# An attention kernel's output bias: added to the residual by GpSimd instead of by a matmul per image

## What was changed

The fp16 product and its two operands are gone. In the setup a matmul of a row of ones with the bias row spreads it over 128 partitions in PSUM, and DVE copies that into a tile `bo_all` of 128 by 512. In the loop GpSimd adds `bo_all` to an image's `resid` in place, in stage 1, after the `vm` copies of that turn; DVE's `add` also waits for it. GpSimd waits for all group-norm transposes before its loop, since they read the same `resid`.

```diff
+        plus = sb("plus", [1, P])
+        bo_all = sb("bo_all", [P, TOK])
-        bo_hl = sb("bo_hl", [64, TOK], F16)
-        inv16 = sb("inv16", [64, P], F16)
@@ gpsimd
+            pool.wait_ge(s.bias_done, 1)
+            pool.wait_ge(s.gT_psum, B)
...
+            def biased(k, ring, u):
+
+                r = resid[:, 2 * k + u, :]
+                g.tensor_tensor(r, r, bo_all[:], ALU.add).then_inc(s.biased, 1)
+
-            pipelined(pool, PAIRS, 4, 6, [(2, values, 0), (2, values, 1)])
+            pipelined(pool, PAIRS, 4, 6, [(2, values, 0), (2, values, 1), (1, biased, 0), (1, biased, 1)])
@@ tensor
             pe.wait_ge(s.setup_v, BROW_STEP)
+            t.matmul(ps[:, 7, 0:C], plus[:], brow[:], start=True, stop=True).then_inc(s.setup_pe, 1)
+            pe.wait_ge(s.bias_done, 1)
...
-                t.matmul(bank_xy, inv16[:], bo_hl[:], start=True, stop=False)
                 for j in range(TILES):
-                    last = t.matmul(bank_xy[:, j * P:(j + 1) * P], ot32[:, u, j * P:(j + 1) * P], w_f[:, 3, :], start=False, stop=j == TILES - 1)
+                    last = t.matmul(bank_xy[:, j * P:(j + 1) * P], ot32[:, u, j * P:(j + 1) * P], w_f[:, 3, :], start=True, stop=True)
@@ vector
-            step(v.memset(bo_hl[:], 0.0))
-            step(v.memset(inv16[:], 1.0 / WS))
+            step(v.memset(plus[:], 1.0))
...
-            step(v.tensor_scalar(brow[:], brow[:], WS, None, ALU.mult))
-            row = brow[:].rearrange("p (o c) -> p o c", o=1).to_broadcast([1, TILES, C])
-            hi, lo = (bo_hl[r:r + 1, :].rearrange("p (o c) -> p o c", o=TILES) for r in (0, 32))
-            step(v.tensor_copy(hi, row))
-            step(v.tensor_copy(lo, row))
-            step(v.tensor_tensor(brow[:], brow[:], bo_hl[0:1, 0:C], ALU.subtract))
-            step(v.tensor_copy(lo, row))
+            dve.wait_ge(s.setup_pe, 4)
+            v.tensor_copy(bo_all[:].rearrange("p (j c) -> p j c", j=TILES),
+                          ps[:, 7, 0:C].rearrange("p (o c) -> p o c", o=1).to_broadcast([P, TILES, C])).then_inc(s.bias_done, 1)
...
                 need(dve, s.y_psum, e + 1)
+                need(dve, s.biased, e + 1)
```

More of the change, by code:

```diff
@@ L29 @@
 GN_EPS, LN_EPS, ATT_EPS = 1e-5, 1e-5, 1e-6
-TABLE_STEP, BROW_STEP = 18, 20
+TABLE_STEP, BROW_STEP = 17, 19
 FIRST = (slice(0, 4), slice(4, B))
@@ L210, in agent_attention @@
             consts_in weights_in masks_in coal_in emb_in r0_in r1_in r2_in r3_in r4_in r5_in r6_in r7_in x0_in x1_in
-            setup_v spread_psum spread_done half_set setup_pe gT_psum gst_done gvar_done gsum_done gmean_psum rstd_done
+            setup_v bias_done biased spread_psum spread_done half_set setup_pe gT_psum gst_done gvar_done gsum_done gmean_psum rstd_done
             xT_psum xi_done q_psum k_psum v_psum q0_done q1_done km_done v32_done vm_done
```

## The computation

```python
x = x + L0_conv(_gn(x), ...)       # x: (32, 16, 32, 128) float32, 32 images of 512 tokens, 128 channels
t = _to_tokens(x)
t = t + L1_attn(_ln_t(t), ...)     # linear attention
t = t + L1_ffn(_ln_t(t), ...)      # top-2 mixture of 8 experts

def L0_conv(x, coalition, masks, ..., Wo, bo):
    xi = x.transpose(0, 2, 1, 3).reshape(b * t, n_a, e) + emb_W[coalition]
    q, k, v = (proj(Wq, bq), proj(Wk, bk), proj(Wv, bv))     # 8 heads of 16
    scores = jnp.einsum('bhqd,bhkd->bhqk', q, k) / sqrt(16)  # 16 agents attend to each other
    attn = jax.nn.softmax(masked, axis=-1)                   # under 5 masks, averaged
    out = jnp.einsum('sbhqk,bhkd->bhqd', attn, v) / 5        # then back to (b * t, n_a, e)
    out = jnp.einsum('bae,ef->baf', out, Wo) + bo
```

## Baseline

| what | value |
|---|---|
| profiled execution | 1129.39 us, span 1127.6 us |
| busy, whole span | PE 972.8 (86%), DVE 835.6 (74%), ACT 668.5 (59%), POOL 550.3 (49%) |
| busy in 240 to 280 us (in the loop) | PE 40.00, DVE 31.09, ACT 26.71, POOL 24.01 of 40; granted clock 1.00 |
| busy in 340 to 360 us (the pipeline drains) | PE 15.38, DVE 14.32, ACT 5.85, POOL 16.42 of 20 |
| `vm`, first copy (L256), POOL | 1043 ns each, x32 |
| `vm`, other copies (L258), POOL | 1568 ns each, x96 |
| residual add (L606), DVE | 692 ns median, x32 |
| bias product (L475), PE | 387 ns median, x32, first at 95.0 us, last at 368.8 us |

### One profiled run, no edit

How to read it: one execution, slowest core, us unless ns; L and a number is a source line. 1 busy time by engine, 2 the same in 40 slices (tenths; PEclk the granted TensorE clock), 3 DMA queues, 4 the chain that set the end, 5 groups by cost and what they waited for, 6 DMA issues and landing times. The chain is left out here.

```text
span 1127.6 us, 39936 instructions
## 1 busy us (share of the span) xinstructions
PE 972.8 (86%) x14086; PEld 825.6 (73%) x14086; DVE 835.6 (74%) x2058; ACT 668.5 (59%) x1348; POOL 550.3 (49%) x588
## 2 busy tenths in 40 slices
PE   4799999899997689788888886249999999999996
PEld 3478777788776345576766765249999999999995
DVE  4687777677776334778888888428888888888885
ACT  1176756566573325777676674137777676767763
POOL 0327474565647621455655655504444444444444
PEclk9899999999999777889999998559999999999998
DMA  9011010111100300112122122557766667666660
GB/s 331 20 40 40 22 32 29 31 31 31 35 20 3 112 19 19 39 51 65 59 67 68 58 65 73 89 147 268 253 237 238 239 241 251 240 239 242 236 226 33
DMA packets 87697, 127.95 MB, mean 113 GB/s; under 512 B 12436, under 2 KB 53555, under 8 KB 87533
## 3 DMA queue, kind: packets, MB, share of 16 engines
q1 hardware_dynamic: 75116, 107.08, 28.0%
q0 software_dynamic: 9120, 17.15, 4.8%
q10 hardware_dynamic: 3298, 1.37, 0.8%
HBM read 31.61 MB, written 20.91 MB: 47 GB/s over the span
## 5 line engine op out<-in xcount | busy, mean ns | idle before, releaser
L1353 POOL DMA_INDIRECT out<-e_y,e_xg x156 | 155.8, 999 | 66.7 <-issue 66.7
L258 POOL TENSOR_SCALAR vm<-v,early 128x512 f32<-128x512 f32 x96 | 148.9, 1568 | 0.0
L824 POOL DMA_INDIRECT rows<-m_rows,m_place x128 | 126.1, 985 | 40.1 <-issue 40.1
L1408 PE MATMUL e_ps<-e_xt,weights 128*128 128x128 f16 x624 | 137.7, 221 | 8.3 <-DMA e_fed<-weights 4.2
L1410 PE MATMUL e_ps<-e_xt,weights 128*128 128x128 f16 x624 | 137.8, 221 | 0.0
L1409 PE MATMUL e_ps<-e_xt,weights 128*128 128x128 f16 x624 | 137.5, 220 | 0.0
L1408 PE MATMUL e_ps<-e_xt,e_fed 128*128 128x128 f16 x624 | 137.5, 220 | 0.0
L1409 PE MATMUL e_ps<-e_xt,e_fed 128*128 128x128 f16 x624 | 137.4, 220 | 0.0
L1410 PE MATMUL e_ps<-e_xt,e_fed 128*128 128x128 f16 x624 | 137.4, 220 | 0.0
L1498 DVE SCALAR_TENSOR_TENSOR e_hid_hl<-e_hid,e_hid_hl 128x512 f16<-128x512 f32 x156 | 108.1, 693 | 17.2 <-ACT e_hid_hl L1471 16.6
L1492 DVE SCALAR_TENSOR_TENSOR e_hid<-e_ps,e_act 128x512 f32<-128x512 f32 x156 | 106.9, 685 | 10.7 <-PE e_ps L1410 9.4
(11 more groups left out here) (262 smaller groups left out, 3082.3 us busy)
## 6 DMA issues: line engine op xcount, KB each, us to landing
e_fed<-weights SPq DMA_DIRECT2D x156, 416.0 KB
e_xg<-rows SPq DMA_DIRECT2D x156, 66.5 KB, 2.3
resid<-in_x SPq DMA_DIRECT2D x8, 1024.0 KB, 14.3
xb<-in_x SPq DMA_DIRECT2D x32, 256.0 KB, 2.6
m_rows<-resid SPq DMA_DIRECT2D x32, 256.0 KB, 2.8
out<-e_y,e_xg POOLq DMA_INDIRECT x156, 3.1
m_w_f<-in_L_ffn_gate_up_proj SPq DMA_DIRECT2D x1, 2048.0 KB, 8.4
rows<-m_rows,m_place POOLq DMA_INDIRECT x128, 2.4
```

The source lines that it names most:

```text
L258: ins = g.tensor_scalar(vm[:, u, :, n, :], full, pair_of[:, n:n + 1], None, ALU.mult)
L824: g.indirect_dma_start(rows_dram, bass.IndirectOffsetOnAxis(ap=place[:, slot, j:j + 1], axis=0), rows[:, slot, j, :], None).then_inc(s.row ...
L1353: nc.gpsimd.indirect_dma_start(out_rows, bass.IndirectOffsetOnAxis(ap=who, axis=0), y[:, slot, i, :], None, bounds_check=B * TOK - 1, oob_ ...
L1408: t.matmul(o, hi, x2[0], start=True, stop=False)
```

## On the chip

Faster: a run takes 0.97% less time than it did.

The kernel after takes 1119.55 us (median of four runs, 1117.59 to 1120.04) against 1131.03 us for the kernel before on the same chip (four runs). The ratio is 0.9903, with a 95% interval of 0.988 to 0.9927: 11.5 us, or 1%, faster.

A forecast was written before the change was run, and what follows sets the result against it. PE was taken to set the loop's pace. From 1130.2 us, 9.6 us for 30 products and 0.5 us for the setup were taken off, giving 1120.1 us, stated as 1120.4 us; range 1117.5 to 1124.0 us.

The forecast's parts named there:

- The product's price, 0.32 us an image: In PE's order in the loop: removing the bias product gives 0.32 us an image, 0.64 us a turn, 9.6 us for 30.
- The setup, half a microsecond gained: Ahead of the group statistics: a short sum, matmul and copy replace the 2.23 us before the statistics, gaining about 0.5 us.
- GpSimd's adds cost nothing: In the loop: two adds a turn, about 1.04 us each, fit GpSimd's 7.5 us wait for PE, leaving some 5 us.
- The rival forecast of a slower kernel: GpSimd's add slows DVE or ACT, or paces the loop and lengthens the drain: some 1133 us; chance of slower 0.04.
- The drain: After the loop: the last two adds fit 3.58 us of idle time; two products beside GpSimd's `vm` chain save nothing.
- DVE keeps up: In the loop: DVE's add, reciprocal, add chain has about half a microsecond spare a turn; the shorter y step takes 0.32 us.

## Review

### Why the prediction was right, and where its terms were off

The main cause of the measured outcome is the bias product's place in PE's own order. PE is busy for all of the loop, so what is taken from its order comes off every turn of two images: 18.71 to 18.81 us before, 17.87 to 17.98 us after. With the product alone put back, and all else of the change kept, the kernel took 1124.9 us against 1125.33 us for the kernel before, and a turn was 18.8 us again. The forecast of 1120.4 us (measured: 1119.55 us) came out by this mechanism. Its gain was too small, some 9.8 us where 11.5 us were measured, and two of its terms were wrong and cancelled in part, which is luck.

- **The product's price, 0.32 us an image: too small for half of the images.** It was read from the product's start to the next matmul's. That holds for the first image of a pair (0.31 us). At the second the price was 0.52 us, since the product also kept the weight load from running ahead: the load stood idle for 0.76 us before it, and the projection behind it started with its weights not yet loaded. The step that failed is taking the start-to-start time behind the instruction as its whole price; the load's idle time ahead of it was in the same timeline. The measure is from the start of the matmul ahead, the k product, to the start of the one behind the projection, the scores: 2.36 us with the product, 1.84 us without. The difference is 0.31 us behind the product, 0.10 us ahead of it and 0.11 us behind the projection; the 0.76 us of the idle load are mostly covered by the k product that streams meanwhile. With the product at the first image only, a turn was 0.31 us above that of the kernel after. Over 12 turns of the loop the change gave 10.24 us, where 12 x 0.64 = 7.7 us was expected.
- **Why the load waits.** With operands of 128 rows in place of 64 the product cost 0.35 us a turn instead of 0.83 us; with 64 rows in fp32 the waits stayed; with a quarter of the columns 0.5 us of the 0.83 us stayed. So about half of the gain was not the product's streaming but its 64 rows among products of 128: by the turns, taller operands alone bring 0.48 of the 0.83 us. The launch with them took 1118.21 us beside 1124.24 us before, one run each, and it had the new setup and GpSimd's adds; the old kernel with nothing but taller operands was not run. The Trainium skill, "TensorE: Matmul & The Clock Gate", section "The mechanism", says that a weight load overlaps a matmul in flight only when their row groups differ; further up, the same section also lets a load run ahead into a background weight buffer. The traces here go against the first of the two: with the product gone, a load of 128 rows (248.81 us) ran under a matmul of 128 rows (from 248.38 us), which use the same rows. The second would allow that, but the load of 64 rows waited all the same (0.76 us). The measurement decides.
- **The setup, half a microsecond gained: right in itself, but it didn't arrive.** The forecast was that a shorter chain for the bias row, ahead of the group statistics, starts everything behind it sooner. From the bias sum to the statistics 0.62 us was saved (2.23 to 1.61 us), and the loop's first two reciprocals (DVE runs one in a turn) still came 0.48 us later. PE stood idle for 3.18 us ahead of the group statistics' matmul in both kernels; its granted clock from 40 to 45 us was 0.53 against 0.76 before, and 0.50 against 0.56 in the next 5 us. That matmul lasted 0.69 us instead of 0.43 us, and the second image was normalised 0.39 us later instead of earlier. The new setup does not bring the longer fall by itself: with the product put back, and a setup that differs from the new one by two short memsets, the clock in that stretch was 0.77 and the first reciprocal came at 65.81 us, against 66.06 us in the kernel before and 66.54 us in the kernel after; with the adds left out and the new setup unchanged, it was 0.58 and 67.10 us. What decides it from one execution to the next is open, and so is whether the half microsecond arrives.
- **GpSimd's adds cost nothing: right, though an add takes 1.25 us and not 1.04 us.** The forecast put them into time in which GpSimd waits for PE. The size came from an instruction that reads one whole tile, and the add reads two; whether that is the reason was not tried. The Trainium skill, "GPSIMD Engine Reference", section "Elementwise — side-by-side cycle accounting", gives 4497 ns for an fp32 add of two tensors with 2048 elements a partition; a quarter of that, 1.12 us, is an estimate by that page, and the trace's 1.25 us is a little more. There was room: GpSimd waits 4.19 us in a turn, not the 5 us forecast, as the adds are longer and the turn is shorter. With the adds left out the ratio to the kernel before was 0.991, with them 0.9903, and a turn was 17.95 us in both. The rival forecast of a slower kernel, in which the adds slow the other engines or pace the loop, is out for the loop; DVE's residual add lasts 692 ns before and after.
- **The drain: right.** The forecast was that the last two adds fit ahead of GpSimd's last chain of `vm` copies, and that the two products beside that chain save nothing. The adds fit into the idle time of 3.58 us and leave 1.08 us, and PE still waits for the chain at its end (1.60 us, 1.61 us before). From the chain's start to the matmul that waits for it is 11.38 us, and was 11.40 us: nothing saved. From there to the last statistics it is 6.46 us instead of 7.09 us, which is 0.32 us for each of the two products behind the chain.
- **DVE keeps up: right, but only just.** The forecast left it half a microsecond, of which 0.32 us would go. Ahead of the second residual add in a turn DVE waited 0.50 us before the change and does not wait now, since the projection comes 0.52 us sooner; the add starts as the reciprocal ends. The next wait of DVE for PE, ahead of the scores' maxima, is 0.25 us long, as before.

### What to carry to other kernels

Price an instruction of a bound PE from the start of the matmul ahead of it to the start of the matmul after next, and take off what these neighbours need where nothing stands between them. A short product with fewer rows than its neighbours can cost more through waiting loads (0.48 us a turn here) than through its columns (0.35 us), and giving it the neighbours' rows is a cheap first step. Moving work to an engine with idle time is free when the idle time stands in the same stage and again in the drain; check both. Here DVE has 0.25 us left where it waits for the scores; whether further savings on PE would be held up there was not tried.

### What the runs showed of the hardware that was not expected

- A weight load of 64 rows did not run ahead under a matmul of 128 rows, in fp16 or fp32 (idle for 0.76 us), nor did a load of 128 rows under a product of 64 (idle for 0.76 us in fp32, 0.23 us in fp16); loads of 128 rows and 128 columns under matmuls of the same size did. Rows are not all of it: the mask sums' load of 128 rows and 64 columns, behind transposes of 128 by 128, began only with its own matmul (at 243.29 us, after 0.17 us idle), and so did the load of 128 by 128 behind the mask sums (at 245.19 us). Columns were not varied alone. A product of twice the rows was cheaper, 0.35 against 0.83 us a turn.
- The granted clock between the setup and the loop, and in the drain, differed between kernels of nearly the same code. With the adds left out it was 0.50 and 0.52 in the drain from 345 to 355 us, where the kernel after had 1.00, and from the last full reciprocal of the loop to the last statistics that trace took 40.84 us against 37.97 us. The longer drain goes with the lower clock. In the kernel after the last add ends at 340.76 us, so leaving the adds out can't have made it longer; one trace's end of the attention says nothing about a change of this size, and the turns do. The stretches of the kernel without adds:

```profile
345.00:350.00 5.00, 4.31 (x37) 3.54 (x28) 4.15 (x12) 1.19 (x2) 5.00 (x5) 0.50 0.00 0
350.00:355.00 5.00, 4.14 (x73) 3.48 (x72) 2.08 (x10) 0.70 (x2) 2.85 (x2) 0.52 0.02 3
```
